# Causal attention on a Trainium2 core: units of 256 keys by 256 queries, two units at a time, in place of 128 keys by 512 queries

## The chip, the cores and the metric

The kernel runs on all 8 cores of one Trainium2 chip. Each core takes one of the 8 batch rows (4096 tokens of 1024 values) and does the whole layer for it; the cores exchange nothing. The metric is the device time in microseconds of the slowest core. Engine names as in the profile: PE is TensorE's matmuls, PEld its weight loads, ACT ScalarE, DVE VectorE, POOL GpSimd, SP the sync engine, which here only issues transfers.

## The reference, cut to what matters

```
x: (8, 4096, 1024); 16 heads of 64; 8 experts with 2048 hidden
n   = layernorm(x)
q, k, v = n @ Wq, n @ Wkv[:, :1024], n @ Wkv[:, 1024:]      # split in 16 heads
s   = (q / 8) @ k.T                                          # per head, 4096 x 4096
p   = where(key > query, 0, exp(s - rowmax(s)))
x   = x + (p @ v / (sum(p) + 1e-8)) @ Wo + bo
t   = layernorm(x)
e   = argmax(softmax(t @ Wr + br));  g = max(softmax(t @ Wr + br))
x   = x + g * (relu(t @ W1[e] + b1[e]) @ W2[e] + b2[e])
```

Every token goes through exactly one of eight experts. The kernel leaves out the row maximum and takes the exponential of the plain scores; the sum over keys comes from a column of ones beside the values, so a value matmul has 65 columns.

## The kernel before, in words

The program has two stages. `stage_att` does the first layernorm, the attention, the output projection, the second layernorm and the routing. `stage_ffn` (line 872 on) does the expert layer on 39 tiles of 128 tokens; the change doesn't touch it.

**Units.** Attention goes over 8 head pairs f (two heads of 64 channels stand on partitions 0 to 63 and 64 to 127), and in each over 8 chunks c of 512 queries. The keys of a chunk are cut into units: one block of 128 keys by 512 queries, in both heads, is a unit of 512 columns a head. Of a chunk's 4c + 3 units the first three hold the four blocks on the diagonal, with 512, 384 and 256 + 128 columns, since masked columns are left out. That makes 136 units a head pair and 1088 in all. A unit is three things:

- `qk(u)`, line 536: on PE, for each block and each head, scores = keys (stationary, 64 rows by 128) times queries (moving, up to 512 columns). The two heads use the two halves of PE's rows and write different PSUM banks. The scores of a unit take two banks, and there are two such buffers, so `qk(u)` waits for the exponential of u - 2 (line 541).
- one ACTIVATE, line 687: ACT reads the scores of both heads (1024 values a partition for a full unit, 768 for a diagonal one of 384 columns) and writes the exponentials in bf16 to one of six buffers.
- `pv(u)`, line 552: on PE, for each head and each 128 queries, the exponentials (stationary, 128 by 128) times the values (moving, 65 columns), eight in a full unit, summed in PSUM over the chunk in one bank a head.

The first three units of a chunk are multiplied on DVE by a triangle (`mask`, line 727). After the last unit of a chunk, `normalize` (line 734) on DVE adds a small number to the sums, takes the reciprocals and multiplies, all of it from PSUM. The first `pv` of the next chunk waits for that multiplication (line 558), since the accumulators are single.

**Fillers.** All other PE work of this stage is cut into groups that run between `qk` and `pv` (`filler`, line 572): X (transposes of normed tokens), K, Q and V (the projections of one head pair for 512 tokens: 8, 8 and 32 matmuls), A (4 transposes that turn a chunk's output), W (half of the output projection of 128 tokens, 8 matmuls), T, R and D (transposes and small matmuls for the routing). Each group accumulates in one of two PSUM banks that alternate, and DVE evicts it (`evict`, line 746); a group waits for the eviction of the group two before (line 576).

**The order** is set by `Plan.schedule` (line 56). It goes through slots, one per unit, and gives each a budget of filler work in microseconds by a cost table of its own (0.5 in the first head pair, 0.34 in the next six, 1.0 in the last, an overdraft or rest of at most -0.6 or +0.25 carried on). A group is started when its inputs are due by the planner's clock, or when its deadline has come, and then it runs whole. In slot s PE does `qk(s + 1)`, the fillers of the slot, and `pv(s - 2)`, with the first `pv` of a chunk one slot later. DVE's loop over the slots (line 852) is written in the matching order: evictions, mask, normalization, then layernorm statistics. W, T, R and D come only in the last head pair and after it.

**Other queues.** SP loads ten constants, then the tokens (line 427), and later moves rows to and from HBM. POOL does the normalizing multiplications of the layernorm, and from the second head pair on issues 128 transfers that convert the expert weights to bf16 in HBM, one for each 6.25 exponentials (line 479). ACT's queue issues the first expert weights when attention ends (lines 698 to 705).

## Time and profile before

| | us |
|---|---|
| runs of the kernel | 2128.0, 2144.32, 2222.15; median 2144.32 |
| the profiled execution, its own time | 2126.64 |
| its span on the slowest core (the profile's) | 2125.1 |
| spans of the eight cores | 2107.4 to 2125.1 |
| PE busy | 1854.5 (87%), 22008 matmuls |
| PE weight loads busy | 1179.9 (56%) |
| ACT busy | 1236.4 (58%), 1730 instructions |
| DVE busy | 656.1 (31%) |
| POOL busy | 553.6 (26%) |
| mean granted clock of PE, by core | 0.947 to 0.959 |

Busy time of PE is the union of its matmuls' spans, which are modelled and overlap, so a busy share near one doesn't say that PE streams all the time. The mean duration of one matmul is longer than the distance between two starts in a dense run; this distance is what a matmul costs there. The idle time in a row of a group is the idle time of its engine just before its instructions, and behind the arrow stands what ended it. The chain of waits is of no use for the change: the profile follows it back only to the expert stage.

### The profile page before, as it was taken

Reading aid. Unit: us, or ns where it says so; the run is one execution under the profiler, and the core shown is the slowest. Engines: PE = TensorE matmul, PEld = TensorE weight load, DVE = VectorE, ACT = ScalarE, POOL = GpSimd, SP = SyncE. Lnnn points to the kernel's source line nnn. Section 1 sums busy time; section 2 is a strip of 40 time slices with the busy share of each in tenths; the row PEclk is TensorE's granted clock in tenths of the full one; section 3 lists DMA queues with packets and bytes.
Section 4 is the critical chain, followed back from the end, with each engine's and each line's share of the span. In section 5 each row is a group of like instructions: output and inputs, shape, how many; then the busy total and the mean of one; then the engine's idle time right before and its main releaser. Section 6 shows DMA issues by size and latency. Waiting matters only on the chain. (4 is left out here: it accounts for less than half of the span.)

```text
span 2125.1 us, 56095 instructions; the slowest of 8 cores (2107.4 to 2125.1 us)
## 1 busy us (share of the span) xinstructions
PE 1854.5 (87%) x22008; PEld 1179.9 (56%) x22008; DVE 656.1 (31%) x1473; ACT 1236.4 (58%) x1730; POOL 553.6 (26%) x636
## 2 busy tenths in 40 slices
PE   2689999999999999999998888842996998969998
PEld 1456655555556555555554444422674765747765
DVE  3663232222221322222215665632221211212211
ACT  2358889889899898999994445501231322222322
POOL 2450000000000000000005455422552543434542
PEclk9789999999999999999998999975998999989999
DMA  7321066575655656555543554467258385492360
GB/s 192 120 54 29 9 94 86 81 96 81 96 82 85 96 86 94 83 81 83 83 72 130 149 149 155 145 228 233 76 184 288 100 282 201 126 358 77 108 219 26
DMA packets 83853, 266.46 MB, mean 125 GB/s; under 512 B 32657, under 2 KB 32785, under 8 KB 77970
## 3 DMA queue, kind: packets, MB, share of 16 engines
q0 software_dynamic: 60992, 185.54, 39.3%
q1 hardware_dynamic: 20306, 60.56, 9.1%
q10 hardware_dynamic: 2304, 16.78, 2.7%
q8 instruction: 187, 3.06, 0.6%
q14 instruction: 64, 0.52, 0.1%
HBM read 581.78 MB, written 112.74 MB: 327 GB/s over the span
## 5 line engine op out<-in xcount | busy, mean ns | idle before, releaser
L687 ACT ACTIVATE arena<-PS 128x1024 bf16<-128x1024 f32 (+1 forms) x1088 | 1044.9, 1000 | 304.1 <-PE PS L545 284.0
L564 PEld LDWEIGHTS PS<-arena 128*128 128x128 bf16 x8448 | 376.5, 98 | 142.1 <-issue 34.3
L1037 ACT ACTIVATE arena<-PS,arena 128x128 bf16<-128x128 f32 x624 | 177.7, 370 | 448.7 <-PE PS L1010 413.7
L545 PE MATMUL PS<-arena 64*128 64x512 bf16 (+3 forms) x2304 | 420.9, 371 | 19.6 <-ACT arena L687 16.7
L564 PE MATMUL PS<-arena 128*128 128x65 bf16 x8448 | 432.6, 195 | 4.2 <-issue 2.2
L588 PE MATMUL PS<-arena 128*128 128x512 bf16 x1024 | 319.1, 388 | 4.0 <-DVE arena L751 2.9
L1010 PEld LDWEIGHTS PS<-arena 128*128 128x128 bf16 x4992 | 283.3, 98 | 12.2 <-issue 3.5
L1010 PE MATMUL PS<-arena 128*128 128x128 bf16 x4992 | 286.5, 220 | 2.8 <-DMA arena<-w_bf,widx 1.7
L1024 PE MATMUL PS<-arena 128*128 128x512 bf16 x1248 | 287.8, 390 | 0.0
L479 POOL DMA_DIRECT2D w_bf<-w_l x128 | 66.1, 517 | 800.1 <-ACT arena L687 799.3
L936 POOL DMA_INDIRECT arena<-w_bf,widx x156 | 156.6, 1004 | 290.6 <-PE PS L1024 207.4
L1024 PEld LDWEIGHTS PS<-arena 128*128 128x128 bf16 x1248 | 123.9, 101 | 147.0 <-issue 15.7
L597 PE MATMUL PS<-arena 128*128 128x128 bf16 x2048 | 170.8, 221 | 0.2 <-DVE arena L756 0.2
L545 PEld LDWEIGHTS PS<-arena 64*128 64x128 bf16 x2304 | 107.7, 93 | 95.9 <-issue 41.7
L612 PE MATMUL PS<-arena 128*128 128x512 bf16 x512 | 138.6, 396 | 22.7 <-DVE arena L770 12.4
L597 PEld LDWEIGHTS PS<-arena 128*128 128x128 bf16 x2048 | 117.1, 98 | 70.1 <-issue 67.6
L588 PEld LDWEIGHTS PS<-arena 128*128 128x128 bf16 x1024 | 73.7, 98 | 137.7 <-issue 121.9
L1062 DVE SCALAR_TENSOR_TENSOR arena<-PS,arena 128x512 f32<-128x512 f32 x78 | 55.0, 747 | 264.2 <-PE PS L1024 264.2
L731 DVE TENSOR_TENSOR arena<-arena,tri_s 128x256 bf16<-128x256 bf16 x256 | 80.6, 339 | 132.0 <-ACT arena L687 131.4
L1044 DVE COPY arena<-PS 128x1024 bf16<-128x1024 bf16 x39 | 26.9, 691 | 263.1 <-PE PS L994 263.1
L758 DVE CAST arena<-PS 128x512 bf16<-128x512 f32 x64 | 44.3, 692 | 205.7 <-PE PS L597 205.6
L756 DVE CAST arena<-PS 128x512 bf16<-128x512 f32 x64 | 44.2, 691 | 203.5 <-PE PS L588 203.4
(107 smaller groups left out, 1040.2 us busy)
## 6 DMA issues: line engine op xcount, KB each, us to landing
w_bf<-w_l POOLq DMA_DIRECT2D x128, 512.0 KB, 5.9
arena<-x_in SPq DMA_DIRECT2D x64, 512.0 KB, 5.2
r_hbm<-arena SPq DMA_DIRECT2D x32, 512.0 KB, 3.8
arena<-w_bf ACTq DMA_DIRECT2D x16, 1024.0 KB, 21.1
r_hbm<-arena SPq DMA_DIRECT2D x32, 256.5 KB, 6.2
arena<-wqkv_l POOLq DMA_DIRECT2D x8, 768.0 KB, 8.9
arena<-w_bf,widx POOLq DMA_INDIRECT x156, 4.1
arena<-wo POOLq DMA_DIRECT2D x1, 1280.0 KB, 9.7
```

The lines of the kernel that those rows point to most:

```text
L479: G.dma_start(w_tab(j)[e, j % 2, :, half * 2048:half * 2048 + 2048], src[e, j % 2, :, half * 2048:half * 2048 + 2048]).then_inc(d_cv[k % 4 ...
L545: mm = T.matmul(S_ps[:, u % 2, h, at:at + w], k_f[n.f % 2][hp, kb * 128:kb * 128 + 128], q_f[hp, n.c * 512 + q0:n.c * 512 + q0 + w], start ...
L564: mm = T.matmul(PV_ps[:, h, o:o + 65], p_sb[:, u % 6, h, at + qb * 128:at + qb * 128 + 128], v_f[n.f % 2][:, kb, h, :], start=n.first and ...
L588: mm = T.matmul(out, w_f[g.f % 2][:, w0 + dc * 128:w0 + dc * 128 + 128], xnT[:, g.c * 4096 + dc * 512:g.c * 4096 + dc * 512 + 512], start= ...
L597: mm = T.matmul(out[:, t * 128:t * 128 + 128], xnT[:, o:o + 128], w_f[g.f % 2][:, 2048 + dc * 128:2048 + dc * 128 + 128], start=dc == 0, s ...
L612: mm = T.matmul(out, attnT[:, o:o + 128], wo_at(fc)[:, g.half * 512:g.half * 512 + 512], start=fc == 0, stop=fc == 7)
L687: A.activation(p_sb[:, s % 6, :, 0:w], S_ps[:, s % 2, :, 0:w], AF.Exp, scale=DH ** -0.5).then_inc(a_exp, 1)
L731: mk = V.tensor_tensor(sub, sub, tri[:].unsqueeze(1).broadcast_to([128, 2, 128]), ALU.mult)
L936: G.indirect_dma_start(pair[b][j], None, w_rows(j), IndirectOffsetOnAxis(widx[:, tile_of(s):tile_of(s) + 1], 0), element_offset=j % 2 * 12 ...
L1010: mm = T.matmul(PS[:, o:o + 128], slot[b][j][:, dc * 512 + i * 128:dc * 512 + i * 128 + 128], xT[s % 2][:, dc * 128:dc * 128 + 128], start ...
L1024: mm = T.matmul(PS[:, 2048 + half * 512:2560 + half * 512], h_sb[:, hc, :], slot[b][4 + hc // 4][:, o:o + 512], start=hc == 0, stop=hc == 15)
L1037: re = A.activation(h_sb[:, hc, :], PS[:, hc * 128:hc * 128 + 128], AF.Relu, bias=bias[b][:, hc:hc + 1])
```

## The change

A chunk is now 256 queries (16 a head pair, `NC`), and a unit is two blocks of 128 keys by 256 queries. Such a unit has the same number of columns as before (512 a head, 384 for the one diagonal unit of a chunk), and there are again 136 a head pair and 1088 in all, 128 of them with 384 columns, as before. A `qk` is now four matmuls of 256 columns (one of the blocks 128 on the diagonal), a `pv` eight of 65 columns as before.

A slot is two units. In slot s PE does `qk(2s + 2)` and `qk(2s + 3)`, then `pv(2s - 2)` and `pv(2s - 1)`, with the fillers behind them, between them or ahead of them, by where a chunk begins (`pv_order`); in the first head pair the fillers stand ahead of the scores. In head pairs 1 to 6 the scores have three buffers, in 0 and 7 two, as before. The accumulators of both heads share one bank. What is left to fillers is one bank in head pairs 1 to 6 and three in the others (`find_bank`); a group waits for the eviction of the group before in its bank. The planner starts a group only when its bank is free by its own clock, unless the group is due.

`normalize` first copies the accumulators (260 values a partition) to SBUF, and the next chunk's first `pv` waits only for this copy. The three operations that follow read the copy. The output tile is double-buffered; a group A has 2 transposes, and there are 128 instead of 64. The diagonal unit is masked by one DVE instruction on both blocks, 128 instead of 256 in all. Three constants (`tris`, `ones`, `iota`) are loaded after the last projection, behind `bo`, instead of at the start. A group W waits for the A of its own 256 tokens. At the start eight tiles instead of four go through the statistics in slot -1.

```diff
     def __init__(self):
+
         self.units = []
         self.first = {}
         for f in range(8):
-            for c in range(NG):
-                blocks = [[(4 * c, 0, 0, 512)], [(4 * c + 1, 0, 128, 384)],
-                          [(4 * c + 2, 0, 256, 256), (4 * c + 3, 256, 384, 128)]]
-                blocks += [[(kb, 0, 0, 512)] for kb in range(4 * c)]
+            for c in range(NC):
+                blocks = [[(2 * c, 0, 0, 256), (2 * c + 1, 256, 128, 128)]]
+                blocks += [[(2 * i, 0, 0, 256), (2 * i + 1, 256, 0, 256)] for i in range(c)]
                 self.first[f, c] = len(self.units)
                 for j, b in enumerate(blocks):
                     self.units.append(Unit(f, c, j, sum(x[3] for x in b), b, j == 0, j == len(blocks) - 1))
         self.nu = len(self.units)
-        self.last = {k: v + 4 * k[1] + 2 for k, v in self.first.items()}
+        self.last = {k: v + k[1] for k, v in self.first.items()}
+        self.np = self.nu // 2
+
+        self.sbuf, self.s_prev, seen = [], [], {}
+        a, b = self.first[1, 0], self.first[7, 0]
+        for u in range(self.nu):
+            k = (u - a) % 3 if a <= u < b else u % 2
+            self.sbuf.append(k)
+            self.s_prev.append(seen.get(k))
+            seen[k] = u
+            if k == 2:
+                self.s2_last = u
+        self.s2_first = a + 2
         self.groups = []
...
 
-    def pv_slot(self, u):
-        return u + 3 if self.units[u].first and u > 0 else u + 2
...
-            steps, cost = {"X": (8, .056), "K": (8, .216), "Q": (8, .216), "V": (32, .056), "A": (4, .056),
+            steps, cost = {"X": (8, .056), "K": (8, .216), "Q": (8, .216), "V": (32, .056), "A": (2, .056),
...
+        def find_bank(slot, t):
+
+            three = slot < first[1, 0] // 2 - 3 or slot >= first[7, 0] // 2 + 2
+            for b in ((4, 5, 7) if three else (7,)):
+                if bank_t.get(b, -9.0) <= t:
+                    return b
+            return None
+
...
+                f = self.units[2 * slot].f
+                cols = self.units[2 * slot].cols + self.units[2 * slot + 1].cols
+                act = 2 * cols * .00087 + .06
+                base = cols / 1024 * .92 + .2
+                budget = (.95, .69, .69, .69, .69, .69, .69, 2.05)[f] + carry
             else:
+                f = 0 if slot < 0 else 8
                 act, base, budget = 0.0, 0.0, 1.0
                 if slot < 0:
                     now = arrive[3] + 5
-            limit = 4 if slot < 0 else NT
...
+            limit = 8 if slot < 0 else NT
+            while n_s1 < limit and (slot < 0 or now >= arrive[n_s1]) and (
...
+                    b = find_bank(slot, t)
+                    if b is None:
+                        if pick[0] > slot:
+                            break
+                        b = 7
                     queue.remove(pick)
-                    cur = [pick[2], 0, pick[0]]
...
+        tris, ones = at(61, .25), at(61.25, .25)
+        iota = at(61.5, .5).bitcast(F32)
...
+        S_ps = PS[:, 0:3072].rearrange("p (b h n) -> p b h n", b=3, h=2)
+        PV_ps = PS[:, 3072:3332].rearrange("p (h t d) -> p h t d", h=2, t=2)
 
         def bank(g):
-            return PS[:, 3072 + g % 2 * 512:3584 + g % 2 * 512]
+            return PS[:, plan.bank[g] * 512:plan.bank[g] * 512 + 512]
 
...
+        def pv_order(s):
+
+            a, b = (2 * s - 2, 2 * s - 1)
+            if s < 1 or b >= nu:
+                return [None], -1
+            if s < plan.first[1, 0] // 2:
+                return [a, b], -1
+            if units[a].first:
+                return [a, b], 0
+            return [a, b, None], (1 if units[b].first else 2)
+
...
             S.dma_start(bo_sb, bo_b).then_inc(d_bo, 16)
+            S.dma_start(tris, tris_in).then_inc(d_bo, 16)
+            S.dma_start(ones, ones_in).then_inc(d_bo, 16)
+            S.dma_start(iota, iota_in).then_inc(d_bo, 16)
+
...
+                if u == plan.s2_first:
+
+                    T.wait_ge(v_ev, plan.s2_free + 1)
+                if plan.s_prev[u] is not None:
+                    T.wait_ge(a_exp, plan.s_prev[u] + 1)
                 for kb, at, q0, w in n.blocks:
                     for h in range(2):
                         hp = slice(h * 64, h * 64 + 64)
-                        mm = T.matmul(S_ps[:, u % 2, h, at:at + w],
+                        mm = T.matmul(S_ps[:, plan.sbuf[u], h, at:at + w],
                                       k_f[n.f % 2][hp, kb * 128:kb * 128 + 128],
-                                      q_f[hp, n.c * 512 + q0:n.c * 512 + q0 + w],
...
                 n = units[u]
                 T.wait_ge(a_exp, u + 1)
                 if n.first:
-                    T.wait_ge(v_ev, ev("V", n.f, n.c))
+                    if n.c % 2 == 0:
+                        T.wait_ge(v_ev, ev("V", n.f, n.c // 2))
                     if n.f + n.c >= 1:
-                        T.wait_ge(v_nrm, 8 * n.f + n.c)
-                if u in masks:
+                        T.wait_ge(v_acc, NC * n.f + n.c)
                     T.wait_ge(v_mask, masks[u])
+                start = n.first
                 for kb, at, q0, w in n.blocks:
                     for h in range(2):
                         for qb in range(w // 128):
-                            o = (q0 // 128 + qb) * 65
-                            mm = T.matmul(PV_ps[:, h, o:o + 65],
+                            mm = T.matmul(PV_ps[:, h, q0 // 128 + qb, :],
                                           p_sb[:, u % 6, h, at + qb * 128:at + qb * 128 + 128],
                                           v_f[n.f % 2][:, kb, h, :],
-                                          start=n.first and qb == 0, stop=n.last, skip_group_check=True)
+                                          start=start, stop=n.last, skip_group_check=True)
+                            start = False
                 if n.last:
                     mm.then_inc(p_pv, 1)
 
...
-                if lo == 0 and i >= 2:
-                    T.wait_ge(v_ev, i - 1)
+                if lo == 0:
+                    if plan.bank_prev[i] is not None:
+                        T.wait_ge(v_ev, plan.bank_prev[i] + 1)
+                    if i == s2_back:
+
+                        T.wait_ge(a_exp, plan.s2_last + 1)
                 if g.kind == "X":
...
             for s in range(-1, plan.n_slots):
-                if s == -1:
+                order, fill = pv_order(s)
+                if fill < 0:
                     for i, lo, hi in plan.fill[s]:
                         filler(i, lo, hi)
+                for u in (2 * s + 2, 2 * s + 3):
+                    if s >= 0 and u < nu:
+                        qk(u)
+                for k, u in enumerate(order):
+                    if k == fill:
+                        for i, lo, hi in plan.fill[s]:
+                            filler(i, lo, hi)
+                    if u is not None:
+                        pv(u)
+                if s == -1:
                     qk(0)
-                    continue
-                if s + 1 < nu:
-                    qk(s + 1)
-                for i, lo, hi in plan.fill[s]:
-                    filler(i, lo, hi)
-                for u in (s - 3, s - 2):
...
+                        w = units[u].cols
+                        A.wait_ge(p_s, u + 1)
+                        A.activation(p_sb[:, u % 6, :, 0:w], S_ps[:, plan.sbuf[u], :, 0:w], AF.Exp,
+                                     scale=DH ** -0.5).then_inc(a_exp, 1)
+                if s == 0:
                     for i in range(4, 8):
...
             def mask(u):
                 V.wait_ge(a_exp, u + 1)
-                for kb, at, q0, w in units[u].blocks:
-                    sub = p_sb[:, u % 6, :, at:at + 128]
-                    mk = V.tensor_tensor(sub, sub, tri[:].unsqueeze(1).broadcast_to([128, 2, 128]), ALU.mult)
-                mk.then_inc(v_mask, 1)
+                sub = p_sb[:, u % 6, :, 0:512].rearrange("p h (k n) -> p h k n", n=256)[:, :, :, 0:128]
+                V.tensor_tensor(sub, sub, tri[:].unsqueeze(1).unsqueeze(1).broadcast_to([128, 2, 2, 128]), ALU.mult
+                                ).then_inc(v_mask, 1)
 
             def normalize(n):
-                r = 8 * n.f + n.c
+
+                r = NC * n.f + n.c
                 V.wait_ge(p_pv, r + 1)
-                acc = PV_ps[:, :, 0:260].rearrange("p h (t d) -> p h t d", d=65)
-                then_chain(V, V.tensor_scalar_add(l_sb[:], acc[:, :, :, 64], EPS_ATT))
+                if r >= 1:
+                    V.wait_ge(v_nrm, r)
+                V.tensor_copy(acc_sb[:], PV_ps).then_inc(v_acc, 1)
+                V.wait_ge(v_acc, r + 1)
+                then_chain(V, V.tensor_scalar_add(l_sb[:], acc_sb[:, :, :, 64], EPS_ATT))
                 then_chain(V, V.reciprocal(li_sb[:], l_sb[:]))
-                if r >= 1:
-                    V.wait_ge(p_grp, ev("A", (r - 1) // 8, (r - 1) % 8))
-                V.tensor_tensor(attn_tm.rearrange("p t h d -> p h t d"), acc[:, :, :, 0:64],
-                                li_sb[:].unsqueeze(3).broadcast_to([128, 2, 4, 64]), ALU.mult).then_inc(v_nrm, 1)
+                if r >= 2:
...
-                        evict(i)
-                if s in masks:
-                    mask(s)
-                if 2 <= s <= nu + 1 and units[s - 2].last:
-                    normalize(units[s - 2])
+                if 2 * s in masks:
+                    mask(2 * s)
+                order, fill = pv_order(s)
+                for k, u in enumerate(order):
+                    if k == max(fill, 0):
+                        for i, lo, hi in plan.fill[s]:
+                            if hi == groups[i].steps:
+                                evict(i)
+                    if k == len(order) - 1 and 2 * s + 1 in masks:
+                        mask(2 * s + 1)
+                    if u is not None and units[u].last:
...
```

## Rows read from the trace of the kernel before

**Rows 1.** Busy PE, PEld, DVE, ACT, POOL by window; clock, DMA share, GB/s.

```profile
0.00:41.50 41.50, 11.16 (x84) 7.01 (x84) 10.94 (x24) 6.05 (x5) 9.84 (x19) 1.00 0.85 220
41.50:140.00 98.50, 65.03 (x677) 41.95 (x676) 70.18 (x159) 39.87 (x41) 43.58 (x68) 0.77 0.32 97
140.00:261.40 121.40, 119.01 (x1497) 73.14 (x1495) 37.98 (x81) 99.12 (x100) 9.52 (x14) 0.99 0.11 19
261.40:1113.50 852.10, 824.40 (x10685) 494.36 (x10683) 212.29 (x534) 776.57 (x817) 69.64 (x134) 1.00 0.58 86
1113.50:1384.60 271.10, 225.87 (x2307) 123.21 (x2304) 163.84 (x411) 135.33 (x143) 129.78 (x116) 0.94 0.47 143
1384.60:1467.60 83.00, 25.52 (x228) 14.60 (x224) 32.19 (x111) 0.48 (x3) 9.09 (x13) 0.65 0.82 253
1467.60:2125.10 657.50, 583.55 (x6552) 425.61 (x6552) 128.70 (x156) 178.97 (x625) 282.18 (x273) 0.94 0.51 170
```

**Rows 2.** Groups by line, head pairs 1 to 6: count, busy, mean ns, idle before.

```profile
L687 ACT ACTIVATE arena<-PS 128x1024 bf16<-128x1024 f32 x721 | 703.3, 1025 | 63.3 <-PE PS L545 50.7 <-issue 0.8
...
L588 PE MATMUL PS<-arena 128*128 128x512 bf16 x792 | 252.0, 385 | 1.1 <-DVE arena L758 0.9 <-DVE arena L754 0.2
L597 PE MATMUL PS<-arena 128*128 128x128 bf16 x1629 | 140.3, 221 | 0.2 <-DVE arena L756 0.2
...
L545 PEld LDWEIGHTS PS<-arena 64*128 64x128 bf16 x1728 | 80.9, 93 | 70.7 <-issue 31.1
L687 ACT ACTIVATE arena<-PS 128x768 bf16<-128x768 f32 x96 | 77.6, 814 | 12.3 <-PE PS L545 9.3 <-issue 0.3
```

**Rows 3.** Who waited for whom, same stretch: us in total, times, longest.

```profile
POOL w_bf L479 <- ACT arena L687: 799.3, 124, 62.7
...
ACT arena L687 <- PE PS L545: 60.0, 91, 2.2
...
PE PS L545 <- ACT arena L687: 13.8, 58, 0.6
```

**Rows 4.** Timeline of one unit: start, length, engine, line, operation, count.

```profile
400.02 0.39 PE L545 MATMUL PS<-arena 64*128 64x512 bf16 x2
...
400.35 0.39 PE L588 MATMUL PS<-arena 128*128 128x512 bf16 x1
...
400.57 0.41 PE L564 MATMUL PS<-arena 128*128 128x65 bf16 x8
...
400.91 0.39 PE L545 MATMUL PS<-arena 64*128 64x512 bf16 x2
```

**Rows 5.** Timeline, scores of a diagonal unit with two blocks.

```profile
404.85 0.34 PE L545 MATMUL PS<-arena 64*128 64x256 bf16 x4
...
405.12 0.61 PE L588 MATMUL PS<-arena 128*128 128x512 bf16 x2
```

**Rows 6.** Timeline, dense runs of one kind.

```profile
106.40 3.84 PE L588 MATMUL PS<-arena 128*128 128x512 bf16 x17
...
410.64 1.23 PE L597 MATMUL PS<-arena 128*128 128x128 bf16 x19
...
1377.16 7.47 ACT L687 ACTIVATE arena<-PS 128x1024 bf16<-128x1024 f32 x8
...
1383.92 1.25 PE L564 MATMUL PS<-arena 128*128 128x65 bf16 x32
```

**Rows 7.** Timeline, a normalization.

```profile
406.08 0.17 DVE L738 TENSOR_SCALAR l_sb<-PS 128x8 f32<-128x8 f32 x1
...
406.72 0.69 DVE L742 TENSOR_TENSOR arena<-PS,li_sb 128x512 bf16<-128x512 f32 x1 [0.17 <-DVE li_sb L739]
```

**Rows 8.** Groups by line, last head pair.

```profile
L612 PE MATMUL PS<-arena 128*128 128x512 bf16 x448 | 122.7, 394 | 17.8 <-DVE arena L770 10.8 <-DVE arena L772 4.2 <-DVE run_sb L794 1.8
...
L619 PE MATMUL PS<-ident_s,arena 128*128 128x128 bf16 x224 | 20.0, 235 | 17.0 <-DVE arena L770 11.2 <-DVE arena L772 5.5 <-POOL arena L470 0.2
```

**Rows 9.** Timeline behind attention: output projection.

```profile
1389.13 5.26 PE L612 MATMUL PS<-arena 128*128 128x512 bf16 x16 [1.98 <-DVE arena L761]
```

161 lines of the change are left out of this document (82 added, 79 removed).

## The prediction

> **What bounds the kernel now.** I cut the span by head pair first [rows 1]. The six middle head pairs take 852.1 us for 816 units, 1.044 us a unit, with PE busy 824.4 us, ACT 776.6 us and the full clock. They are two fifths of the span, and the change is aimed at them. The first head pair takes 219.9 us: PE is full only in its second part (119.0 of 121.4 us); in the first it is busy 65.0 of 98.5 us at a mean clock of 0.77, and waits for normed tokens. The last takes 271.1 us, with PE busy 225.9. Then come 83.0 us with the transfers busy 0.82 of the time, and 657.5 us of experts that the change doesn't touch.
>
> Second, the groups and waits of the middle stretch [rows 2, 3]. ACT is idle 75.6 us ahead of its exponentials, 60.0 of it put down to the score matmuls of PE; PE waits for ACT only 13.8 us. So PE sets the pace and ACT follows closely. ACT has a floor: eight exponentials back to back take 7.47 us, so with a last one of 1.03 the distance is 6.44 / 7 = 0.92 us [rows 2, 6]. A diagonal one is 0.21 us shorter (814 against 1025 ns), 0.71.
>
> Third, where PE's time goes [rows 4, 6]. In a dense run a 512-column matmul costs (3.84 - 0.39) / 16 = 0.216 us, a 128-column one (1.23 - 0.22) / 18 = 0.056, a value matmul (1.25 - 0.19) / 31 = 0.034 at most. Inside a unit eight value matmuls span 0.41 us, so (0.41 - 0.19) / 7 = 0.031 each. The two heads' scores run side by side: 512 columns cost 0.216 for both, yet the next matmul starts 0.33 after the first. So turning from full rows to half rows costs 0.11. From the first value matmul to the next scores it is 0.34, where 8 x 0.031 = 0.25 is streamed: 0.09 for turning back. Each unit pays **0.20 us for two turns**.
>
> By hand, a unit on PE is 0.33 + 0.34 = 0.67. For 816 units that is 547, less 96 small ones at 0.11, so 536. The fillers are 792 x 0.216 + 1629 x 0.056 = 262, with 11 for 192 transposes of the outputs: 273 [rows 2]. Together 809, against 852 measured. The surplus of 43 us is waiting and irregularity.
>
> **The change, part by part.**
>
> *Two units back to back.* Two turns instead of four for each pair. Middle: 408 pairs x 0.20 = 82 us less PE time, so 727. ACT's floor there is 720 x 0.92 + 96 x 0.71 = 731. Both engines are then equally loaded, and I take the larger, 731.
>
> *What surplus stays.* It was 43 us with a slack of one score buffer. Three buffers let ACT run a unit ahead, which evens out uneven fillers, so I keep about half, 21. To this comes the handoff of the accumulators: now 1.33 us pass from the first operation of the normalization to the end of the third [rows 7], and the next chunk waits for them; then for a copy of 260 values, between the 0.17 us of 8 values and the 0.69 us of 512, in proportion 0.43, with 0.2 us of signal on each side about 0.8. It happens 16 times a head pair instead of 8. Mostly a pair of `qk` or a filler of 0.65 us covers it; a bare 0.8 at the second chunk and 0.2 at some seven others make 2.2 us a head pair, 13 in all. So 731 + 34 = 765: **-87 us**. Bounds: no surplus left, 731 (-121); the whole of it and the handoff, 787 (-65).
>
> *Scores in 256-column pieces.* 4352 weight loads and matmuls instead of 2304. The diagonal unit already does it [rows 5]: pieces of 256 and 128 columns in both heads, and the next kind starts 0.27 us after the first, that is 384 / 512 x 0.216 = 0.16 and the turn of 0.11. Nothing for the second block's weights: I take 0.
> The Trainium skill (TensorE: Matmul & The Clock Gate, section "Part 3: Packing small matmuls — row/col tiling") says that a weight load overlaps a running matmul only if it goes to another row group; the second block's keys go to the rows that are busy. By this rule the row would be longer, and my sum would lose what I work out as the second rival.
>
> *First head pair.* Only two score buffers, and now `qk(2s + 3)` waits for the exponential of 2s + 1, with the values and the next fillers behind it in PE's queue. Its last 100 units are bound by PE: 50 x 0.20 = 10 at best, 0 if that wait eats it. In the first part tokens are late whatever attention does; eight tiles of statistics at once can help or hold up DVE's first mask, ±5. I take **-8** (-15 to +5).
>
> *Last head pair.* 68 x 0.20 = 14 less. PE's idle time before W and T is 34.8 us, 31.7 of it for evictions of the two banks [rows 8]; with three banks I halve it, -16. W of the last chunk's first half now moves ahead of attention's end, 32 matmuls, +7. **-23** (0 to -35).
>
> *Behind attention.* These 32 matmuls leave it; there they run partly at the half clock, 16 in 5.26 us [rows 9], so up to 11 us, but transfers fill that stretch: **-4** (0 to -11).
>
> *At no cost.* DVE gets 64 more copies, reciprocals, products and evictions: about 10 us a head pair on 35.4, of 128; its free time hides them. Masks: half as many of twice the size. In the last head pair DVE is at 163.8 of 271; there the cover is thinner, which is in the bounds. The three constants: 3 issues of SP are moved past the last projection, ahead of its token loads and POOL's bias; that happens once, and is in the bounds of the last head pair; at the start SP's tokens come that much earlier, but I count no gain. POOL's 128 conversions wait for exponentials all along (799.3 us [rows 3]) and come 10% closer, with DMA share 0.58 going to 0.65. ACT's wait for them comes later in the head pair.
>
> Sum: -87 - 8 - 23 - 4 = -122. The profiled execution took 2126.6 us by itself, with 1.5 outside its span, so 2005. The median of the runs, 2144.3, is 0.8% above that execution, and the same added to 2005 gives 2021. I predict **2020 us**.
>
> **Rivals.** The measurement can tell 2% from no change, so faster means below 2101 and slower above 2187.
>
> 1. *ACT is already the bound.* Its busy time is 776.6 of 852.1, and if its instructions can't come closer than their busy share shows (0.95 a unit), the middle gains 75 at most, with waits 60, and the sum is 95: 2050. For it: ACT's five tenths of idle time are small. Against: the run at 0.92.
>
> 2. *Each second block pays its weights.* If a load isn't hidden, 1024 units (64 had a second block before) x 0.093 us, the span of such a load [rows 2], cost 95 us: nearly all that the turns return. The sum is -27, so 2117. Against: [rows 5]. For: there the second piece was the smaller one.
>
> 3. *One filler bank: slower.* Between the last matmul of a group and the first of the next in the same bank stand an eviction of 0.69 us and two signals, 1.0 us; PE's queue is in order, so scores and values behind the group wait too. A head pair has 24 groups K, Q, V and 16 groups A. The planner avoids starting one in the slot in which another ended, but not when it is due, and 40 groups on 68 slots, each of K, Q and V needing two to three slots at 0.69, is about all that fits. If a due group falls into such a slot k times in a head pair, the middle loses 6 x k us. At k = 20, half the groups, the gain is gone (2020 + 120 = 2140). Slower than 2187 needs k = 28: 24 groups and a few A, which gives 2190 to 2260 if all are due. Against: the budget of 0.69 x 68 = 47 us covers the work of 45, so few should fall due. A part of it, k = 5 to 10, is 2050 to 2080.
>
> 4. *The pair doesn't stay a pair.* If PE waits inside it, between `qk(2s + 2)` and `qk(2s + 3)` for ACT, no turn is added, but values and fillers stand behind. With three buffers this needs PE ahead of ACT, where it costs nothing; with two it is my doubt on the first and last head pair: +15, 2035.
>
> **How the numbers follow.** The forecast and rival 4 with it: 0.55, all faster. Rival 1: 0.13, faster 0.12. Rival 2: 0.12, faster 0.02, the same 0.09, slower 0.01. Rival 3: 0.20, faster 0.08, the same 0.07, slower 0.05. So faster 0.77, the same 0.17, slower 0.06. The bounds of the sum alone: best -121 - 15 - 35 - 11 = -182, worst -65 + 5 = -60, so 1960 to 2085, the ends unlikely together. The range that holds 8 in 10 is 1975 to 2105: it takes in rivals 1, 4 and the mild part of 3, and leaves out rival 2 and the slow end, with about 0.03 below.
>
> **What would show it.** In the timeline of the changed kernel the first of eight score matmuls to the next kind is 0.54 us (4 x 0.107 + 0.11); 0.73 or more means exposed weights. The middle head pairs: 765 us, ACT busy nearly all of it, starts of exponentials mostly 0.92 apart, PE idle slightly more than now. The idle time before K, Q and V by evictions stays under 10 us; 30 or more is rival 3. The first `pv` of a chunk waits for the copy at most 13 us in all. The last head pair at 248, W waiting less for evictions. The prediction fails if the middle doesn't come below 800, or if the last head pair or the transfers behind it give back what it gained.

## The result, and the profile after

The changed kernel is **slower**: 2220.64 us, the median of 4 runs (2205.51 to 2333.83), against 2156.4 us for the kernel before, the median of 4 runs beside them. The ratio is 1.0326, with a 95% interval from 1.0274 to 1.0379; one run of 2333.83 us was disturbed and is left out of the ratio. I had predicted 2020 us and a range up to 2105. The profiled execution took 2217.7 us, its span on the slowest core 2216.1.

The stages come from the same windows as in [rows 1]. Columns: the stretch and its length, busy time of PE, PEld, DVE, ACT and POOL, granted clock, DMA share, GB/s.

```profile
45.20:273.40 228.20, 179.92 (x2398) 115.17 (x2394) 114.49 (x267) 133.06 (x141) 53.02 (x82) 0.86 0.19 52
273.40:1192.70 919.30, 780.92 (x12120) 498.24 (x12121) 275.97 (x721) 750.65 (x818) 69.61 (x134) 0.96 0.54 80
1192.70:1461.50 268.80, 228.93 (x2669) 130.84 (x2670) 182.34 (x434) 129.28 (x143) 122.36 (x108) 0.93 0.46 140
1461.50:1545.00 83.50, 27.17 (x272) 16.60 (x269) 38.73 (x130) 0.46 (x2) 16.64 (x20) 0.65 0.88 268
1545.00:2216.00 671.00, 595.51 (x6552) 429.37 (x6552) 128.65 (x156) 178.54 (x625) 281.58 (x273) 0.95 0.49 167
```

PE did get less work in the middle six head pairs: 780.9 us busy against 824.4 [rows 1]. But its idle time there rose from 27.7 to 138.4 us. I expected 765 us for this row and it took 919.3. The gap between my 2005 and the 2217.7 measured is 213 us: 154 in the middle, 21 in the last head pair (268.8 against 248), 16 in the first (228.2 against 212), 5 behind attention (83.5 against 79), 14 in the experts (671.0 against 657.5) and 4 before the first exponential. Of these 154, some 115 are idle time of PE beyond what I had left it, and 39 busy time. The experts' share isn't the change's: counted from its first matmul, that stage takes 630.0 us at the median of the eight cores, and took 636.8 before.

Groups of PE by line in the middle (shape and count, busy and mean, idle time before and its releasers):

```profile
L623 PE MATMUL PS<-arena 128*128 128x65 bf16 x6339 | 284.3, 196 | 25.9 <-DVE acc_sb L809 17.1 <-issue 6.8 <-ACT arena L754 1.5
L604 PE MATMUL PS<-arena 64*128 64x256 bf16 x3074 | 259.2, 279 | 15.4 <-ACT arena L754 9.1 <-issue 6.1
L652 PE MATMUL PS<-arena 128*128 128x512 bf16 x768 | 214.1, 394 | 26.2 <-DVE arena L831 16.8 <-DVE arena L834 8.1 <-DVE arena L827 1.2
L668 PE MATMUL PS<-ident_s,arena 128*128 128x128 bf16 x192 | 27.0, 223 | 69.3 <-DVE arena L831 27.7 <-DVE arena L827 25.6 <-DVE arena L829 12.7
L754 ACT ACTIVATE arena<-PS 128x1024 bf16<-128x1024 f32 x721 | 690.1, 1032 | 140.4 <-PE PS L604 136.8
```

And two of the kernel before, values and transposes A:

```profile
L564 PE MATMUL PS<-arena 128*128 128x65 bf16 x6344 | 321.7, 194 | 3.9 <-issue 2.2 <-DVE arena L754 0.2
L604 PE MATMUL PS<-ident_s,arena 128*128 128x128 bf16 x192 | 18.5, 218 | 8.6 <-DVE arena L742 8.1
```

The fourth row of the first fence is the largest of the new waits. The transposes A (line 668) have 27 us of work and 69.3 us of waiting, for the evictions of K, Q and V (lines 827, 829 and 831). Before, A waited 8.6 us, nearly all of it for the normalization. The waits say how many there are (us in total, times, longest):

```profile
PE PS L668 <- DVE arena L831: 27.7, 23, 1.7
PE PS L668 <- DVE arena L827: 25.6, 24, 1.2
PE PS L623 <- DVE acc_sb L809: 17.1, 36, 0.9
PE PS L652 <- DVE arena L831: 16.8, 12, 1.6
PE PS L668 <- DVE arena L829: 12.7, 12, 1.1
PE PS L652 <- DVE arena L834: 8.1, 6, 1.5
```

That is 59 waits of groups A in six head pairs, 66.0 us, 1.12 us each; and 18 of groups K or Q, 24.9 us. In the timeline (start, length, engine) one such place is this:

```profile
641.11 0.61 PE L604 MATMUL PS<-arena 64*128 64x256 bf16 x8
641.65 0.67 PE L623 MATMUL PS<-arena 128*128 128x65 bf16 x16
...
644.24 1.34 PE L661 MATMUL PS<-arena 128*128 128x128 bf16 x21
645.68 0.69 DVE L831 CAST arena<-PS 128x512 bf16<-128x512 f32 x1 [3.35 <-PE PS L661]
646.63 0.27 PE L668 MATMUL PS<-ident_s,arena 128*128 128x128 bf16 x2 [1.06 <-DVE arena L831]
646.85 0.57 PE L604 MATMUL PS<-arena 64*128 64x256 bf16 x8
647.34 2.64 ACT L754 ACTIVATE arena<-PS 128x1024 bf16<-128x1024 f32 x3 [1.72 <-PE PS L604]
```

The projection V ends, and A follows in the same slot and the same bank. PE stands for 1.06 us, 0.69 of it the eviction; the scores of the next pair stand behind it in PE's queue, and ACT runs dry for 1.72 us. The third score buffer doesn't help, because the scores aren't issued. At 641.11 one also sees that the turns went as forecast: eight score matmuls of two units take 0.54 us to the next kind.

Last, the clock. The granted clock of the middle is 0.96 and was 1.00. Around one of its falls, columns as in the first view:

```profile
425.00:435.40 10.40, 7.64 (x144) 5.60 (x140) 5.09 (x14) 8.17 (x10) 0.52 (x1) 1.00 0.58 100
435.40:442.20 6.80, 6.08 (x46) 2.92 (x46) 2.94 (x10) 4.02 (x6) 0.52 (x1) 0.50 0.48 77
```

At the start of head pair 2 PE is busy only 7.64 of 10.40 us, and then the clock falls from its upper level (2.4 GHz) to the lower (1.2) for 6.8 us. Eleven such stretches make 71.7 us in the middle; on the slowest core of the kernel before there were none. At half speed and nine tenths busy they cost, as an estimate, 71.7 x 0.5 x 0.9 = 32 us.

### The profile page after: what moved, and what is told of

It reads as the page before. It is cut to its first block and busy times, and to the rows that moved or that the text cites. A ratio compares the mean times of both kernels' runs of the same rounds, so it can differ in the third digit from the quotient of the medians.

```text
span 2216.1 us, 61094 instructions; the slowest of 8 cores (2132.4 to 2216.1 us)
## 1 busy us (share of the span) xinstructions
PE 1821.5 (82%) x24056; PEld 1195.4 (54%) x24056; DVE 751.4 (34%) x1729; ACT 1198.0 (54%) x1730; POOL 553.0 (25%) x636
## 3 DMA queue, kind: packets, MB, share of 16 engines
q0 software_dynamic: 60992, 185.54, 37.7%
## 5 line engine op out<-in xcount | busy, mean ns | idle before, releaser
L754 ACT ACTIVATE arena<-PS 128x1024 bf16<-128x1024 f32 (+1 forms) x1088 | 1007.1, 1005 | 417.7 <-PE PS L604 413.0
L623 PE MATMUL PS<-arena 128*128 128x65 bf16 x8448 | 380.9, 197 | 53.0 <-DVE acc_sb L809 43.2
L623 PEld LDWEIGHTS PS<-arena 128*128 128x128 bf16 x8448 | 311.2, 99 | 188.3 <-issue 181.3
L604 PE MATMUL PS<-arena 64*128 64x256 bf16 (+1 forms) x4352 | 353.8, 277 | 24.3 <-ACT arena L754 12.6
L1090 PE MATMUL PS<-arena 128*128 128x128 bf16 x4992 | 307.4, 222 | 34.0 <-issue 28.2
L1090 PEld LDWEIGHTS PS<-arena 128*128 128x128 bf16 x4992 | 290.3, 99 | 57.0 <-issue 46.4
L652 PE MATMUL PS<-arena 128*128 128x512 bf16 x1024 | 284.8, 399 | 33.2 <-DVE arena L831 16.8
L1104 PE MATMUL PS<-arena 128*128 128x512 bf16 x1248 | 280.9, 384 | 0.0
L604 PEld LDWEIGHTS PS<-arena 64*128 64x128 bf16 x4352 | 164.8, 96 | 176.3 <-issue 135.4
L1104 PEld LDWEIGHTS PS<-arena 128*128 128x128 bf16 x1248 | 121.8, 99 | 142.0 <-issue 6.9
L652 PEld LDWEIGHTS PS<-arena 128*128 128x128 bf16 x1024 | 86.9, 101 | 110.5 <-issue 59.3
L661 PE MATMUL PS<-arena 128*128 128x128 bf16 x2048 | 143.4, 221 | 1.8 <-DVE arena L829 0.9
L676 PE MATMUL PS<-arena 128*128 128x512 bf16 x512 | 133.5, 402 | 13.0 <-DVE arena L843 6.6
L661 PEld LDWEIGHTS PS<-arena 128*128 128x128 bf16 x2048 | 119.8, 99 | 5.9 <-issue 5.1
L809 DVE COPY acc_sb<-PS 128x260 f32<-128x260 f32 x128 | 54.8, 428 | 140.9 <-PE PS L623 140.0
L668 PE MATMUL PS<-ident_s,arena 128*128 128x128 bf16 x256 | 36.4, 225 | 73.4 <-DVE arena L831 29.0
L829 DVE CAST arena<-PS 128x512 bf16<-128x512 f32 x64 | 44.2, 691 | 154.4 <-PE PS L652 148.8
## 6 DMA issues: line engine op xcount, KB each, us to landing
arena<-w_bf ACTq DMA_DIRECT2D x16, 1024.0 KB, 23.7
```

The costliest lines, as they stand in the source:

```text
L604: mm = T.matmul(S_ps[:, plan.sbuf[u], h, at:at + w], k_f[n.f % 2][hp, kb * 128:kb * 128 + 128], q_f[hp, n.c * 256 + q0:n.c * 256 + q0 + w] ...
L623: mm = T.matmul(PV_ps[:, h, q0 // 128 + qb, :], p_sb[:, u % 6, h, at + qb * 128:at + qb * 128 + 128], v_f[n.f % 2][:, kb, h, :], start=sta ...
L652: mm = T.matmul(out, w_f[g.f % 2][:, w0 + dc * 128:w0 + dc * 128 + 128], xnT[:, g.c * 4096 + dc * 512:g.c * 4096 + dc * 512 + 512], start= ...
L661: mm = T.matmul(out[:, t * 128:t * 128 + 128], xnT[:, o:o + 128], w_f[g.f % 2][:, 2048 + dc * 128:2048 + dc * 128 + 128], start=dc == 0, s ...
L676: mm = T.matmul(out, attnT[:, o:o + 128], wo_at(fc)[:, g.half * 512:g.half * 512 + 512], start=fc == 0, stop=fc == 7)
L754: A.activation(p_sb[:, u % 6, :, 0:w], S_ps[:, plan.sbuf[u], :, 0:w], AF.Exp, scale=DH ** -0.5).then_inc(a_exp, 1)
```

## The experiments

Six kernels looked for the cause, and three (e3, e8, e9) for the worth of a turn. The table has the median over the eight cores, in one profiled execution each, of each stage, of PE's idle time in the middle ahead of scores (qk), values (pv), K and Q, and A, and of the time in the middle at the lower clock (us). The rows under the experiments are of the slowest core. Where an edit is long, only its main lines are shown.

| | first | middle | last | idle qk | pv | K, Q | A | low clock |
|---|---|---|---|---|---|---|---|---|
| before | 220.9 | 853.4 | 268.7 | 13.9 | 5.2 | 1.1 | 8.6 | 0 |
| after | 226.9 | 917.0 | 269.0 | 14.6 | 25.8 | 26.4 | 69.3 | 64.9 |
| e1 three banks | 227.9 | 892.4 | 258.0 | 73.1 | 20.1 | 3.1 | 0.9 | 3.4 |
| e2 eviction first | 227.1 | 901.8 | 269.5 | 14.4 | 28.4 | 13.5 | 69.3 | 59.7 |
| e3 four turns | 230.1 | 951.6 | 276.7 | 0.2 | 7.9 | 30.5 | 70.2 | 46.1 |
| e4 A by 512 | 214.9 | 838.7 | 263.3 | 12.6 | 20.9 | 22.8 | 10.7 | 41.0 |
| e5 = e4 + e2 | 215.2 | 821.6 | 261.1 | 14.7 | 22.8 | 12.8 | 5.5 | 27.3 |
| e6 pairs, 512 queries | 218.6 | 889.4 | 269.6 | 57.0 | 37.7 | 2.1 | 3.6 | 10.2 |
| e7 = e4, conversion late | 215.3 | 813.6 | 266.0 | 5.7 | 13.8 | 22.4 | 10.3 | 23.9 |
| e8 = e5, four turns | 217.5 | 866.3 | 268.0 | 4.8 | 10.4 | 17.0 | 4.9 | 20.5 |
| e9 = e1, four turns | 229.5 | 879.1 | 260.6 | 22.5 | 11.7 | 5.2 | 3.0 | 6.8 |

**e1: two score buffers and three filler banks throughout.**

```diff
-            k = (u - a) % 3 if a <= u < b else u % 2
+            k = u % 2
...
-            three = slot < first[1, 0] // 2 - 3 or slot >= first[7, 0] // 2 + 2
+            three = True
```

> Against the changed kernel: three filler banks in every head pair, paid with the third score buffer (two buffers everywhere); units, pairs and copies as changed. Middle head pairs now 919 us on the slowest core, against 716 us by the sum of rates. Theory B, the single filler bank and its in-order waits cost most of the rest (97 us of PE idle ahead of K, Q, V and A, the half clock behind them, ACT starved): the middle comes to 790 to 830 us, idle ahead of K, Q, V and A under 20 us, clock in the middle at least 0.99, the last head pair unchanged, the run at 2085 to 2130. Rival H, the sixteen handoffs of short chunks cost it whatever the banks: middle 880 or more. Rival S, the third score buffer was what held the pace up: slower than the changed kernel.

Measured: 2179.87 us, ratio 1.0172 (1.0058 to 1.0286); middle 892.4 us.

```profile
L601 PE MATMUL PS<-arena 64*128 64x256 bf16 x3072 | 283.2, 272 | 76.3 <-ACT arena L748 68.4 <-issue 3.4
L662 PE MATMUL PS<-ident_s,arena 128*128 128x128 bf16 x192 | 26.4, 219 | 1.0 <-DVE arena L809 0.9
```

(The edit also holds the last transposes T back behind the last W, as e4 to e9 do; that touches the end of attention only.) The waits for banks are gone, so the single bank caused them. The lower clock went with them, though one edit can't say by which of its two parts. A new wait came: scores now wait 68.4 us for an exponential, and 58 us of PE's idle time lie inside a pair, ahead of its second unit. So the middle became 25 us shorter and not the 87 or more that theory B expected. By its number, 892 against "880 or more", the rival with the sixteen handoffs came true; the rows give another reason, and e6 asks for it. Two things make the gain look smaller than it is: with three banks the planner puts 40 more K or Q matmuls and 104 more of V into the middle, some 14 us by the rates of [rows 6], and the last head pair, which had them, is 11 us shorter.

**e2: on DVE, the copy of the accumulators, then the eviction, then the rest of the normalization.**

```diff
                 V.tensor_copy(acc_sb[:], PV_ps).then_inc(v_acc, 1)
+
+            def norm_tail(n):
+                r = NC * n.f + n.c
                 V.wait_ge(v_acc, r + 1)
...
                     if u is not None and units[u].last:
+                        for n in late:
+                            norm_tail(n)
                         normalize(units[u])
+                        late = [units[u]]
```

> Against the changed kernel: DVE copies the accumulators, then does the slot's eviction of K, Q, V, and only then the other three operations of the normalization. Banks, buffers and plan as changed. Theory B says that an A that follows a group in the same slot waits for its eviction, 1.7 us where the eviction stands behind a whole normalization and 1.1 us elsewhere: idle ahead of A falls from 69 us by 10 to 25 us, the middle by 15 to 40 us. Rival H (the handoff of the accumulators is what costs): the copy is where it was, so no change within 5 us.

Measured: 2255.04 us in one run, in which the expert stage of one core took 717 us against 644 at the median; the middle is what counts, 901.8, 15 less. That A's wait would fall by 10 to 25 us was wrong: it didn't move (69.3). The wait of K and Q halved instead (26.4 to 13.5). So DVE's order explains half of the wait of K and Q; the waits of A, 1.12 us on average with an eviction of 0.69 in each, are mostly the bare distance of eviction and signals.

**e3: four turns a slot, all else as after.**

```diff
-                for u in (2 * s + 2, 2 * s + 3):
-                    if s >= 0 and u < nu:
-                        qk(u)
+                if s >= 0 and 2 * s + 2 < nu:
+                    qk(2 * s + 2)
                 for k, u in enumerate(order):
+                    if k == 1 and s >= 0 and 2 * s + 3 < nu:
+                        qk(2 * s + 3)
...
```

> Against the changed kernel: PE does the second unit's scores behind the first unit's values, so a slot has four turns between half rows and full rows instead of two. All else as changed. If a turn costs 0.10 us, as read from the trace, PE gets 408 x 0.20 = 82 us more to do in the middle; where PE waits for evictions anyway nothing is hidden by it, since its queue is in order, so the middle grows by 50 to 85 us. Rival: turns are free or hidden (ACT's pace covers them): under 15 us.

Measured: 2255.83 us in one run, middle 951.6, 35 more, less than the least expected (50), since something was hidden after all.

```profile
274.90:1232.20 957.30, 846.03 (x12117) 487.10 (x12114) 275.11 (x721) 763.36 (x816) 69.60 (x134) 0.97 0.53 77
```

PE is busy 65.1 us more than in the kernel after, for 816 turns: 0.08 us each (a little low, since the lower clock took 10 us less on this core). But 32 us of idle time ahead of scores and values went away (14.6 + 25.8 to 0.2 + 7.9). About half of what the turns cost is hidden where PE waits anyway.

**e4: A for 512 queries, four output tiles, four transposes and one eviction for two chunks.**

```diff
-            for c in range(NC):
-                r = NC * f + c + 2
+            for c in range(NG):
+                r = NC * f + 2 * c + 4
                 after = last[r // NC, r % NC] // 2 if r < 8 * NC else nu
-                add(min(last[f, c] // 2 + 3, after), "A", f, c)
+                add(min(last[f, 2 * c + 1] // 2 + 6, after), "A", f, c)
```

> Against the changed kernel: group A covers 512 queries again (64 groups of 4 transposes instead of 128 of 2), with four output tiles in place of two, so its deadline lies up to three slots later. One filler bank, three score buffers, DVE's order as changed. Theory B: half of the groups that are started behind another in the same slot go, and so do half of their waits: idle ahead of A from 69 us to 20 to 40, the middle down by 40 to 70 us. Rival H: the handoffs are as many, down by under 15 us.

Measured: 2121.34 us in one run, beside 2155.79 before; middle 838.7, **78 less**, more than expected, and A waits 10.7 us where 20 to 40 were. (To make room for the tiles the edit moves a few small tensors, and the planner reckons 0.6 us in place of 0.35 for A's eviction.)

```profile
256.50:1094.30 837.80, 766.93 (x12152) 498.29 (x12153) 266.74 (x675) 747.55 (x818) 69.61 (x134) 0.97 0.62 88
...
L625 PE MATMUL PS<-arena 128*128 128x65 bf16 x6348 | 282.7, 196 | 19.7 <-DVE acc_sb L811 13.0 <-issue 4.9 <-ACT arena L756 1.4
L606 PE MATMUL PS<-arena 64*128 64x256 bf16 x3074 | 255.9, 275 | 12.3 <-issue 7.1 <-ACT arena L756 4.5
L654 PE MATMUL PS<-arena 128*128 128x512 bf16 x776 | 211.9, 387 | 22.1 <-DVE arena L837 7.5 <-DVE arena L834 7.4 <-DVE arena L830 6.2
L670 PE MATMUL PS<-ident_s,attn_tm 128*128 128x128 bf16 x192 | 19.3, 225 | 10.3 <-DVE arena L834 4.2 <-DVE arena L832 4.1 <-DVE arena L830 1.3
```

On this core PE's idle time fell from 138.4 to 70.9 us, and 59.0 of these 67.5 are A's (69.3 to 10.3). Its busy time fell by 14.0, 7.7 of it in A's own transposes; the rest goes with the clock, at the lower level for 44.4 us in place of 71.7. So the one bank isn't bad in itself. The two plans say what changed: in the kernel after, the planner has 55 of the middle's 96 groups A right behind a K, Q or V in the same slot and the same bank, and in e4 3 of 48. The run doesn't take apart its two reasons, fewer groups and later deadlines. The planner alone, worked through without a run, has 6 of 96 with small groups and the later deadlines, and 34 of 48 with large groups and the old ones: it points to the deadlines, that is to the two output tiles.

**e5: e4 and e2 together.**

> Both edits that helped alone: group A by 512 queries with four output tiles, and DVE's eviction ahead of the rest of the normalization. One filler bank, three score buffers, pairs of units. The middle (median of the cores) was 917.0 us in the changed kernel, 838.7 with the first edit, 901.8 with the second. Theory B (waits for evictions in the single bank are the loss): the two overlap, since the A that waited is gone, so 15 to 25 us on top: middle 812 to 825, half clock under 30 us, the run 1 to 4% below the kernel before. Rival: the second edit helped only through A, so nothing on top: 835 to 842.

Measured: 2106.64 us against 2144.5, ratio **0.9792** (0.9743 to 0.9841); middle 821.6. It beats both kernels: the interval lies below 1, with a gain of 2% inside it.

```profile
L756 ACT ACTIVATE arena<-PS 128x1024 bf16<-128x1024 f32 x721 | 684.8, 1033 | 53.0 <-PE PS L606 47.9
```

ACT's idle time before full exponentials is 53.0 us, and was 140.4. As e2 had given 15 us alone, so the same edit gives 17 here.

**e6: chunks of 512 queries and accumulators in two banks as before, but pairs; two score buffers, two filler banks.**

```diff
-NC = 16
+NC = 8
...
-                blocks = [[(2 * c, 0, 0, 256), (2 * c + 1, 256, 128, 128)]]
-                blocks += [[(2 * i, 0, 0, 256), (2 * i + 1, 256, 0, 256)] for i in range(c)]
+                blocks = [[(4 * c, 0, 0, 512)], [(4 * c + 1, 0, 128, 384)],
+                          [(4 * c + 2, 0, 256, 256), (4 * c + 3, 256, 384, 128)]]
+                blocks += [[(kb, 0, 0, 512)] for kb in range(4 * c)]
...
```

> The chunks and units of the kernel before (512 queries, 128 keys, 8 chunks a head pair), with the order of the changed one: two units back to back, accumulators copied by DVE before normalizing. Two score buffers, two accumulator banks, two filler banks. It compares with the run with two score buffers and three filler banks (middle 892.4 us, of which 73.1 us PE idle ahead of scores, waiting for ACT). Theory P: with two buffers the pair itself waits for ACT, whatever the geometry: 60 to 80 us idle ahead of scores, middle 870 to 895. Rival H, the sixteen short chunks were a good part of it: idle ahead of scores under 30 us and middle under 850.

Measured: 2187.41 us in one run, middle 889.4, nearly e1's.

```profile
L602 PE MATMUL PS<-arena 64*128 64x512 bf16 x1440 | 257.0, 383 | 52.5 <-ACT arena L747 47.4
```

Two geometries with two score buffers give the same middle within 3 us, and in both PE waits for ACT ahead of scores: 57.0 us here, a little under the 60 to 80 expected, and 73.1 in e1. The rest isn't alike: values wait 37.7 us against 20.1, on this core 23.7 of it for the triangle (line 794), which three units of a chunk need here. So half as many handoffs bring nothing in sum, as long as pairs share two score buffers; that the smaller units cost nothing isn't shown by it (see e9).

**e7: e4, with the 128 conversion transfers moved behind the second layernorm.** With them go the first loads of expert weights. The stretch behind attention grows to some 705 us, so its whole time (2720.69) isn't compared.

> Group A by 512 queries (middle 838.7 us), and the 128 conversions of expert weights moved from the middle to behind the second layernorm, so that in the middle nearly nothing but instructions is moved by DMA; the end of the run becomes some 100 us later and is not compared. Rival I, that PE waits for its instructions because the transfers are busy (idle of up to 4.6 us that no semaphore ends, a few a core): these gaps go, and the middle falls by 15 us or more. Theory B: the middle stays within 8 us of 838.7.

Measured: middle 813.6, 25 less than e4.

```profile
259.60:1074.40 814.80, 757.38 (x12151) 494.86 (x12152) 266.42 (x675) 746.05 (x817) 3.42 (x6) 0.99 0.04 8
L607 PE MATMUL PS<-arena 64*128 64x256 bf16 x3074 | 253.7, 274 | 5.6 <-ACT arena L757 4.8
L626 PE MATMUL PS<-arena 128*128 128x65 bf16 x6347 | 278.9, 195 | 13.8 <-DVE acc_sb L804 13.3 <-issue 0.2
```

With the transfers at 0.04 in place of 0.62, "issue" ahead of values falls from 4.9 to 0.2 us, ahead of scores from 7.1 to 0.8 at most, and the lower clock from 41.0 to 23.9. Moving the transfers gives the middle 25 us. POOL's work of issuing them went too (69.6 to 3.4 us busy), and how either reaches PE isn't shown.

**e8: e5 with four turns a slot** (the edit of e3).

> The kernel of A by 512 queries with the eviction ahead of the normalization's tail, and in it alone the order of a slot changed: the first score unit of the pair, the first value unit, the second score unit, the second value unit, so four turns a slot and not two. Theory T (a turn costs 0.10 us and here PE is the bound): 408 slots x 0.20 = 82 us more PE time in the six middle head pairs; some 15 us of PE's waits for ACT ahead of the scores cover a part, so the middle goes from 822 to 875-905 us. Theory P (with the filler waits gone ACT and the short chunks set the pace, so turns are hidden): middle below 850. The idle time before A stays at 5-10 us by both.

Measured: 2153.84 us, ratio 1.0071 (1.0019 to 1.0123); middle 866.3, 45 more than e5.

```profile
L606 PE MATMUL PS<-arena 64*128 64x256 bf16 x3074 | 255.0, 274 | 18.8 <-issue 9.4 <-ACT arena L756 4.3
```

```profile
L606 PE MATMUL PS<-arena 64*128 64x256 bf16 x3074 | 312.8, 276 | 10.0 <-issue 5.5
```

The first row is e5, the second e8: the same 3074 matmuls fill 57.8 us more, since they stand in twice as many runs and so overlap less. Such rows can't be added, because scores and values overlap at a turn too; PE as a whole is busy 66.0 us more. Neither theory holds in full: 866 lies between 850 and 875. PE's waits covered about a third of the turns. This is the clearest price: with the waits for banks mostly gone, **a pair is worth 45 us** here in the middle (the cores of e5 take 814 to 824 us, those of e8 862 to 873), and about 2.8% of the kernel (1.0071 against 0.9792, each against the kernel before beside it).

**e9: e1 with four turns a slot.**

> The kernel with two score buffers and three filler banks, with the same change of order: a slot has four turns. Theory W (with two score buffers the pair waits for the exponential of 2s+1, 73 us of PE idle ahead of the scores; with the units apart these waits go and 82 us of turns come): middle 892 plus or minus 20, idle ahead of scores 73 down to under 20. Theory T alone (turns are added and the waits stay, since ACT is the bound anyway): middle 940-975. If it falls below 860, the waits of the pair cost more than the turns return, and pairing with two buffers is a loss by itself.

Measured: 2198.15 us in two runs (2154.89 and 2241.41, too far apart to read a sign); middle 879.1, 13 less than e1.

```profile
L601 PE MATMUL PS<-arena 64*128 64x256 bf16 x3072 | 310.2, 274 | 23.0 <-ACT arena L751 21.3 <-issue 1.2
```

Theory W's range holds it; the 860, below which pairing with two buffers was to count as a loss, it doesn't reach. It is a small loss in the middle all the same, since no core of e9 takes longer than 887.9 us and none of e1 less than 888.7: the pair saves turns (at the median PE is busy 792.3 us against 836.7) but stands 73.1 us ahead of scores instead of 22.5. The three buffers aren't an extra of the change, they are its condition; and they take the bank whose lack made it slower.

e9 shows one thing more. It has as many turns as the kernel before and as many score buffers, and one filler bank more, yet its middle takes 26 us longer (879.1 against 853.4). Some 8 of these are the 192 transposes in twice the groups (26.5 us busy against 18.5), 5 are projections that it does in the middle and the kernel before elsewhere, and the rest is idle time ahead of scores, values and K and Q. So chunks of 256 queries and slots of two units cost something of their own; no run takes the two apart.

## Why the prediction was wrong, point by point

**Right in kind, too large in size: the turns are fewer and have a price.** I put 0.10 us on a turn and 82 us on the middle. e3 and e8 give 65 us of PE time for 816 turns, 0.08 each; of that 45 us show in the time where the banks hardly wait. The term was a fifth too large in size, and what PE's waits cover of it was left out.
The Trainium skill (TensorEngine Tiling (Array Packing), "Key Properties") says that a change of the tiling mode drains the engine. The trace agrees as far as each change has a price, 0.08 us; it doesn't show what the time goes into.

**Right: no exposed weights.** Eight score matmuls of two units take 0.54 us to the next kind, as in the sum. Rival 2 is out.
By the rule of the Trainium skill that a load overlaps only a matmul in another row group (TensorE: Matmul & The Clock Gate, "Part 3: Packing small matmuls — row/col tiling"), the second block's weights would have shown here; the trace doesn't agree, and the measurement decides.

**Rival 1 did not come.** ACT never became the bound: even in e7 it is busy 746.0 of 814.8 us. No kernel reached the floor of 731.

**Wrong: "What surplus stays", 34 us.** This is the step that failed: it took the single filler bank to cost nothing beyond the old surplus. I halved the surplus because a third score buffer evens out fillers. But a filler that waits blocks PE's queue, scores too, and no buffer helps against that. Idle PE rose by 110.7 us, to 138.4, where my own terms left it 23 (765 - 742): 60.7 of the rise came ahead of A (69.3 against 8.6), 25.1 ahead of K and Q, 22.0 ahead of values, the rest small. PE's busy time fell by 43.5 us and not by 82. Of the 38 missing, some 32 are the lower clock, 17 the turns' smaller price (82 - 65) and 8.5 the groups A, since 192 transposes in 96 groups take 27.0 us and took 18.5 in 48; 9 go the other way for projections that moved to the last head pair. These add up to 48, so one term or more is too large, by 10 in all; the clock's is the roughest. The handoff was near: 17.1 us for the copies against 13.

**Rival 3 was the one that happened, and its count was too low.** Of its 0.20 I gave 0.05 to a slower kernel and let that need k = 28 waits a head pair; against it stood that 47 us of budget covered 45 us of work. But the budget doesn't say when a group comes due. A group A is due when its output tile is needed again, two chunks on:

```
                r = NC * f + c + 2
                after = last[r // NC, r % NC] // 2 if r < 8 * NC else nu
                add(min(last[f, c] // 2 + 3, after), "A", f, c)
```

So it must run at most three slots behind its chunk's last unit, and can't before the normalization, while K, Q or V holds the only bank two or three slots long. It then goes right behind that group, due. The planner of the changed kernel could have told this before the prediction: 55 of 96 groups A stand so in its plan, and 59 wait in the trace. The 18 waits of K or Q it wouldn't have told: its plan starts none in the slot in which its bank's last group ended, and these come from evictions that DVE does late (e2). Together they make k = 13, at 1.18 us each where I had 1.0. They took 91 us, and 2020 + 78 by the rival's own formula would still have been 2098, inside my range. What took it outside is mostly what the formula lacked: the lower clock (some 25 to 32 us), the turns' smaller price (17), and the two head pairs below (37).

**Wrong: first head pair, -8; +6 to +8 measured.** Its values wait 13.8 us, 12.9 of it for the accumulators' copy, where they waited 0.1 before, and the transposes of tokens wait 19.2 us against 9.4, 8.0 of it for evictions of A. A itself waits 1.6 us, and 20.6 before. So the handoff, a term that I had put on the middle alone, was missing here. e4 took this head pair to 214.9 us, -6 against before: the edit to the groups A gives 12 us here too, though there are three banks.

**Wrong: last head pair, -23; 0 measured at the median.** The part on evictions came out:

```profile
L676 PE MATMUL PS<-arena 128*128 128x512 bf16 x448 | 117.6, 402 | 12.7 <-DVE arena L843 6.3 <-DVE arena L845 3.3 <-DVE arena L834 1.3
L683 PE MATMUL PS<-ident_s,arena 128*128 128x128 bf16 x198 | 16.2, 222 | 5.4 <-DVE arena L843 2.7 <-POOL arena L526 1.7 <-DVE arena L845 0.7
L623 PE MATMUL PS<-arena 128*128 128x65 bf16 x1056 | 48.2, 198 | 13.4 <-DVE acc_sb L809 13.2 <-issue 0.2
```

W and T wait 18.1 us where it was 34.8 [rows 8], 17 less against the 16 forecast. But values now wait 13.2 us for a copy, which on DVE stands behind masks, statistics and evictions: the handoff again. And PE's work didn't fall, 228.9 us against 225.9, because some 17 us of projections (48 and 111 matmuls) stand in this head pair, where it had 8 matmuls of 2 us. They have a second effect. The sync engine loads `bo` and the tokens for the output projection only when the last projection is done, and POOL adds the bias behind that. First after, then before: the projections that end last, V after and Q or K before (durations in ns, first and last start), the load, the bias; and after, one eviction that waits for it and the values behind:

```profile
L661 PE MATMUL PS<-arena x2048: 216/219/314, 55.9 to 1226.5; 128*128 128x128 bf16 x187
1226.86 0.35 SPq L483 DMA_DIRECT2D arena<-bo_b  x1
1233.48 4.63 POOL L572 TENSOR_TENSOR arena<-arena 128x1024 f32<-128x1024 f32 x2 [70.24 <-DMA arena<-x_in]
1235.92 0.69 DVE L843 TENSOR_TENSOR arena<-PS,arena 128x512 f32<-128x512 f32 x1 [8.15 <-POOL arena L572]
1238.99 0.49 PE L623 MATMUL PS<-arena 128*128 128x65 bf16 x6 [5.32 <-DVE acc_sb L809]
```

```profile
L588 PE MATMUL PS<-arena x1024: 376/389/634, 34.1 to 1117.7; 128*128 128x512 bf16 x171
1118.16 0.35 SPq L431 DMA_DIRECT2D arena<-bo_b  x1
1123.98 9.32 POOL L516 TENSOR_TENSOR arena<-arena 128x1024 f32<-128x1024 f32 x4 [30.56 <-DMA arena<-x_in]
```

The last projection's last matmul starts 34 us into this head pair, and 4 us into it before; the first bias comes at 41 us and came at 10, on all cores. DVE waits 8 us or more for it in all on every core, and the longest wait of values, 5.3 us, lies behind that. In e1, with the same buffers and banks as the kernel after in this head pair, that matmul starts 6 us in, the bias comes at 14 us, and it takes 258.0 us, 11 less. That fits, and is half of what I had forecast. No W moved ahead of attention's end: 448 are in the window, as before, so the +7 and the -4 for them were both wrong (83.5 us behind attention, 83.0 before).

**What stays open.** e5's 821.6 us lie 57 above my 765. Waits ahead of values are 22.8 of them, the lower clock some 12, and part are transfers (e7). What the transfers hold up stays open, and so does what the 26 us between e9 and the kernel before are in detail.

## What to carry to other kernels

When a change takes a buffer from one use for another, count in the new order how often each user comes right behind the one before it, forced by its deadline; the work over the budget says nothing of it, and the planner alone, with no chip, had the count here (55, and 59 in the trace). A wait in an in-order queue costs what stands behind it, so a third score buffer can't cover for a filler that waits ahead of the scores. And in this kernel two units back to back need three score buffers: with two, the wait for the exponential took back more than the turns gave (e9 against e1, by 13 us). Last, look at what else waits for the work that a new order pushes back: here the load of the bias stood behind the last projection.

## What was new of the hardware

The granted clock didn't follow PE's busy share. At the median of the cores, the kernel after, busy 85% of the middle, spent 64.9 us there at 1.2 GHz; e1, busy 89%, with its many short waits for ACT, spent 3.4; e4, busy 91%, spent 41.0. No run takes apart what decides it.

And PE can stand with nothing to wait for that the profile shows. Its longest case in the kernel after comes in the middle of a pair:

```profile
1168.89 0.39 PE L604 MATMUL PS<-arena 64*128 64x256 bf16 x4
1173.85 0.61 PE L604 MATMUL PS<-arena 64*128 64x256 bf16 x4 [4.57 <-issue]
```

Some 17 us of the middle are such stops, put down to "issue" ahead of scores, values, A and V (6.1 + 6.8 + 3.4 + 0.8); in the kernel before they were 2.2. In e7, without the transfers, they are 1.3 us at the median of the cores. But in e6, with the transfers, they are 1.1, and separating the pair takes e5's 21.5 to 7.0 in e8. So the transfers aren't enough for them; the order of PE's work has a part, and which one stays open.
